# Two-layer graph attention with residual norms: a new order of work on TensorE, ScalarE and VectorE, and one predicated copy per group

**Trace summary.** The page is one execution under the profiler, slowest core; times in us unless marked ns, Lnnn a source line. Parts: engine busy times, 40 slices in busy tenths (PEclk is TensorE's granted clock), DMA queues, the critical chain, the costliest instruction groups (busy, mean ns, idle before and its releaser), DMA issues.

```text
span 1129.5 us, 16204 instructions
## 1 busy us (share of the span) xinstructions
PE 718.4 (64%) x3263; PEld 480.5 (43%) x3263; DVE 760.9 (67%) x4008; ACT 701.1 (62%) x2047; POOL 796.9 (71%) x803
## 2 busy tenths in 40 slices
PE   2377878777787777767734556565666566667630
PEld 1255656555565555555623455454552111112100
DVE  3677888877877878677774576676627866666650
ACT  0469899877887877788632443444446765555640
POOL 6777777777777777776007777777762777777775
PEclk9987988878878788787857787878857966665665
DMA  5357677666656766667207788978753332222210
GB/s 141 89 191 236 223 240 223 201 203 226 207 192 191 229 202 200 225 207 251 89 29 226 237 261 261 276 250 264 242 165 123 102 92 81 84 84 88 82 35 27
DMA packets 81840, 196.96 MB, mean 174 GB/s; under 512 B 19746, under 2 KB 21815, under 8 KB 81732
## 3 DMA queue, kind: packets, MB, share of 16 engines
q1 hardware_dynamic: 56558, 148.29, 40.9%
q0 software_dynamic: 25184, 47.65, 14.1%
HBM read 122.71 MB, written 77.22 MB: 177 GB/s over the span
## 4 chain that ended last, share of the span: by engine, by line
POOL 43%; issue 22%; DMA 13%; ACT 7%; DVE 7%; PE 5%; SPq 2%; POOLq 0%; ACTq 0%; DVEq 0%
POOL xs L438 22%; POOL h_res L438 13%; POOL out_dram L442 8%; DMA xs<-x_all,row_tab 5%; DMA out_dram<-yb,at_last 4%; ACT yb L642 3%; DMA h_res<-in_edge_attr 2%; ACT h_res L642 2%; DMA x_all<-h_res 2%; ACT node_out L642 1%; DMA h_res<-in_x,dst_tab 1%; PE psum L606 1%; DVE match L889 1%; DVE nst L1016 1%; PE psum L532 1%
## 5 line engine op out<-in xcount | busy, mean ns | idle before, releaser
L442 POOL DMA_INDIRECT out_dram<-yb,at_last x196 | 195.7, 998 | 83.5 <-issue 53.3
L438 POOL DMA_INDIRECT h_res<-in_x,dst_tab x196 | 207.0, 1056 | 59.7 <-issue 59.1
L438 POOL DMA_INDIRECT xs<-in_x,src_tab x196 | 200.6, 1024 | 61.6 <-issue 59.4
L438 POOL DMA_INDIRECT xs<-x_all,row_tab x196 | 188.0, 959 | 61.5 <-issue 55.5
L642 ACT ACTIVATE h_res<-node_in,shift,rstd 128x128 f32<-128x128 f32 (+1 forms) x392 | 155.7, 484 | 10.9 <-DMA x_all<-h_res 8.6
L642 ACT ACTIVATE yb<-psum,shift,rstd 128x128 f32<-128x128 f32 x196 | 73.8, 457 | 94.3 <-DMA out_dram<-yb,at_last 86.9
L740 ACT ACTIVATE xsT<-psum 128x512 f32<-128x512 f32 x49 | 29.2, 595 | 153.8 <-PE psum L606 153.8
L627 PE MATMUL psum<-node_out,ident_inv 128*128 128x512 f32 x98 | 77.2, 880 | 66.2 <-DVE node_out L1152 66.2
L1152 DVE SCALAR_TENSOR_TENSOR node_out<-node_out,same_prev,xsT 128x128 f32<-128x128 f32 x196 | 67.2, 343 | 71.9 <-ACT xsT L764 71.7
L606 PE MATMUL psum<-ident,xs 128*128 128x128 f32 x196 | 41.8, 351 | 98.3 <-DMA xs<-x_all,row_tab 98.0
L532 PE MATMUL psum<-xsT,h_res 128*128 128x512 f32 x98 | 79.2, 902 | 24.5 <-ACT h_res L693 24.3
(11 more groups left out here) (253 smaller groups left out, 1921.5 us busy)
## 6 DMA issues: line engine op xcount, KB each, us to landing
x1d_in<-x_all SPq DMA_DIRECT2D x98, 256.0 KB, 3.6
node_in<-in_x SPq DMA_DIRECT2D x48, 512.0 KB, 4.3
x_all<-h_res SPq DMA_DIRECT2D x48, 512.0 KB, 5.7
out_dram<-node_out SPq DMA_DIRECT2D x48, 512.0 KB, 3.3
x_all<-yb SPq DMA_DIRECT2D x49, 256.0 KB
src_b<-src_t SPq DMA_DIRECT2D x49, 256.0 KB, 6.7
node_in<-x_all SPq DMA_DIRECT2D x24, 512.0 KB, 8.3
h_res<-in_edge_attr SPq DMA_DIRECT2D x7, 784.0 KB
```

The costliest lines, as they stand in the source:

```text
L438: return pool.indirect_dma_start(out=to, out_offset=None, in_=table, in_offset=bass.IndirectOffsetOnAxis(ap=idx, axis=0))
L442: return pool.indirect_dma_start(out=table, out_offset=bass.IndirectOffsetOnAxis(ap=idx, axis=0), in_=rows, in_offset=None, bounds_check=l ...
```

**Starting point.**

| | before |
|---|---|
| median of 3 runs | 1124.32 us |
| profiled execution, its own time | 1131.25 us |
| span of its trace | 1129.5 us |
| busy: PE, DVE, ACT, POOL | 718.4, 760.9, 701.1, 796.9 us |
| indirect DMAs, POOL: x[dst], x[src], stage 2, scatter (196 each) | 1056, 1024, 959, 998 ns each |
| chain that ended last: POOL, "issue", DMA | 43%, 22%, 13% of the span |

**Task.**

```python
def gnn0(V, E, src, dst):                     # attention per edge, softmax per destination
    Q = (V[src] @ Wq + bq).reshape(-1, 8, 16)
    K = (V[dst] @ Wk + bk).reshape(-1, 8, 16)
    Vv = (V[dst] @ Wv + bv).reshape(-1, 8, 16)
    scores = einsum('ehd,ehd->eh', Q, K) / sqrt(16) + (E @ Wb + bb)
    ex = exp(scores - segment_max(scores, dst)[dst])
    alpha = ex / segment_sum(ex, dst)[dst]
    return segment_sum(alpha[..., None] * Vv, dst).reshape(N, 128) @ Wo + bo

def gnn1(x, W, a, src, dst):                  # one softmax over all edges
    h = x @ W
    att = softmax(leaky_relu((h @ a[:128])[src] + (h @ a[128:])[dst], 0.2))
    return segment_sum(att[:, None] * h[src], dst)

x = layernorm(x + gnn0(x, edge_attr_64, src, dst))
x = layernorm(x + gnn1(x, W1, a1, src, dst))
```

**Patch.** On each of the three engines the operations of a step are put in another order, and the later ones of a group move by one step (score from s-2 to s-3, the weighing by shares from s-3 to s-4, the residual sum from s-5 to s-6, the norm's apply from s-6 to b-6 with b = s-1, the store to s-8). Logarithm and exponential of the node norms are now taken a step later, at the start of ScalarE's list. The drain gets one step more, and the ring of x[dst] two slots more. The extremes of split segments are collected in chunks of 8 groups in place of 14 to 16. In stage 3 ScalarE weighs group s+1 between the norm's exponential and its apply, and four scaled additions of a tile on VectorE become one `copy_predicated` over the group's four tiles, with two additions after the last group.

```diff
-    DRAIN = 7
-    XS, XD, XDT, YB, NI, NX, NO, SB, XI = 4, 8, 4, 4, 3, 3, 2, 7, 4
+    DRAIN = 8
+    XS, XD, XDT, YB, NI, NX, NO, SB, XI = 4, 10, 4, 4, 3, 3, 2, 7, 4
-    CAPS = ((0, 16), (16, 32), (32, 46), (46, GROUPS))
+    CB = 8
+    CAPS = [(lo, min(lo + CB, GROUPS)) for lo in range(0, GROUPS, CB)]
...
 # TensorE, the list of a step s (stage 1)
-  hv_T(s-4)  s_mm(s-2)  q_mm, k_mm(s-1)  v_mm(s-3)  o_mm(s-4)  transposes xs, xd(s)
+  transposes xs, xd(s)  q_mm, k_mm(s-1)  o_mm(s-5)  v_mm(s-3)  hv_T(s-4)  s_mm(s-2)
-                if s == GROUPS + 2:          # the correction's steps, on all three engines
+                if s == GROUPS + 3:
 # TensorE, stage 2: the transposes of xs(s) now come ahead of the products with w1 of s-1
...
 # ScalarE, stage 1
-  hT(s-4)  yb apply(s-6)  qT(s-1)  node_x1(s-1)  exp(s-2)  node_out(s-1)  xsT, xdT(s)  Ln, Exp of norms(s)
+  hT(s-5)  Ln, Exp of norms(b)  xsT, xdT(s)  qT(s-1)  yb apply(b-6)  exp(s-3)  node_x1(b)  node_out(b)
...
 # VectorE, stage 1
-  ratio, shift(s-1)  run_sum(s-3)  yb(s-5)  inv(s-3)  score(s-2)  edge_mul(s-1)  share(s-3)  run_max(s-2)
-  bn_stats y(s-5)  fall(s-2)  node_in + bias(s)  args(s-2)  prodT(s-1)  edge_bias(s-1)  hv(s-3)
-  slot(s-2)  bn_stats node(s)  bn_aggr
+  run_sum(s-4)  prodT(s-2)  inv(s-4)  score(s-3)  yb(s-6)  share(s-4)  run_max(s-3)  edge_mul(s-2)  hv(s-4)
+  fall(s-3)  bn_stats y(s-6)  args(s-3)  ratio, shift(b)  node_in + bias(s)  edge_bias(s-2)
+  slot(s-3)  bn_stats node(s)  bn_aggr
...
 # ScalarE, stage 3
+            weigh(0)
             for s in range(GROUPS + 3):
-                if edge(s):
-                    wait(act, r_chain, (s - 1) * G)
-                    ... # four Copy of h_res by att into xa
-                    last.then_inc(xa_done, 1)
                 g = s - 3
                 if edge(g):
                     fn(rstd[:, g % 2, 0:G], logs[:, 0:G], ACT.Exp, scale=-0.5).then_inc(e_rstd, 1)
+                if edge(s + 1):
+                    weigh(s + 1)
+                if edge(g):
                     act.wait_ge(e_shift, g + 1)
...
 # VectorE, stage 3
-                        v.scalar_tensor_tensor(part[:, :], tile(agg[:, a % 2, :], t),
-                                               first_last[:, a * G + t:a * G + t + 1], part[:, :],
-                                               ALU.mult, ALU.add).then_inc(own_chain, 1)
+                        v.copy_predicated(part[:, :, :], ends_here[:, a * G:(a + 1) * G].unsqueeze(2)
+                                          .to_broadcast([P, G, D]),
+                                          agg[:, a % 2, :].rearrange("p (t d) -> p t d", t=G)).then_inc(own_chain, 1)
...
+            c.link(v.tensor_tensor(part[:, 0:2, :], part[:, 0:2, :], part[:, 2:4, :], ALU.add))
+            c.link(v.tensor_tensor(part[:, 0, :], part[:, 0, :], part[:, 1, :], ALU.add))
```

More of the change, by code:

```diff
@@ L174, in gnn_kernel @@
         share = sb("share", [P, G * H])
-        cap_part = sb("cap_part", [P, 2, 16 * H])
+        cap_part = sb("cap_part", [P, 2, CB * H])
         caps = sb("caps", [P, 2, H, len(CAPS)])
@@ L201, in gnn_kernel @@
         xa, agg = xsT, node_out[:, 0, :].rearrange("p (u w) -> p u w", u=2)
-        part = sb("part", [P, D])
+        part = dots[:, :].rearrange("p (t d) -> p t d", t=G)
+        ends_here = sb("ends_here", [P, TILES], i32)
         diag = sb("diag", [P, P])
@@ L375, in _ @@
                             .then_inc(out_stored[out_no(k) % NO], 16)
-                g = s - 6
+                g = s - 8
                 if edge(g):
@@ L512, in _ @@
                     tr(bank[6][0:H, 2 * P:3 * P], whole[:, :], ident[:, :]).then_inc(prep_pe, 1)
+                if edge(s):
+                    pe.wait_ge(got_src[s % XS], use(s, XS) * 16 * G)
+                    wait(pe, xs_turned, s)
+                    for t in range(G):
+                        tr(bank[0][:, t * P:(t + 1) * P], tile(xs[:, s % XS, :], t), ident[:, :])
+                    pe.wait_ge(got_dst[s % XD], use(s, XD) * 16 * G)
+                    wait(pe, xd_turned, s)
+                    for t in range(G):
+                        last = tr(bank[1][:, t * P:(t + 1) * P], tile(xd[:, s % XD, :], t), ident[:, :])
+                    last.then_inc(xT_done, 1)
+                g = s - 1
+                if edge(g):
+                    pe.wait_ge(xd_turned, g + 1)
+                    wait(pe, q_done, g)
+                    mm(bank[2], wq[:, :], xsT[:, g % 2, :], start=True, stop=True).then_inc(q_mm, 1)
+                    wait(pe, prod_done, g)
+                    mm(bank[3], wk[:, :], xdT[:, g % XDT, :], start=True, stop=True).then_inc(k_mm, 1)
+                g = s - 5
+                if edge(g):
+                    pe.wait_ge(hv_turned, g + 1)
+                    wait(pe, y_done, g)
+                    if g == 0:
+                        pe.wait_ge(prep_act, 3)
+                    add_bias(bank[6], 1)
+                    for t in range(G):
+                        last = mm(tile(bank[6], t), tile(hT[:, g % 2, :], t), wo[:, :], start=False, stop=t == G - 1)
+                    last.then_inc(o_mm, 1)
+                g = s - 3
+                if edge(g):
+                    wait(pe, hv_done, g)
+                    add_bias(bank[5], 0)
+                    for t in range(G):
+                        last = mm(tile(bank[5], t), tile(xdT[:, g % XDT, :], t), wv[:, :], start=False,
+                                  stop=t == G - 1)
+                    last.then_inc(v_mm, 1)
                 g = s - 4
@@ L592, in _ @@
             for s in range(GROUPS + 1):
+                if edge(s):
+                    pe.wait_ge(got_x1[s % XS], use(s, XS) * 16 * G)
+                    wait(pe, x1_turned, s - 1)
+                    for t in range(G):
+                        last = tr(bank[2 + s % 2][:, t * P:(t + 1) * P], tile(xs[:, s % XS, :], t), ident[:, :])
+                    last.then_inc(x1_T, 1)
                 g = s - 1
@@ L601, in _ @@
                     last.then_inc(h_mm, 1)
[L602 to L607, removed]
                 if s + LEAD < GROUPS:
@@ L646, in _ @@
             for s in range(STEPS):
-                g = s - 4
+                g = s - 5
                 if edge(g):
@@ L661, in _ @@
[L661 to L687, removed]
+                b = s - 1
@@ new lines, in _ @@
+                if 0 <= b < GROUPS + 6:
+                    act.wait_ge(var_done, b + 1)
+                    wait(act, shift_done, b - 1)
+                    wait(act, rstd_done, b)
+                    wait(act, x1_applied, min(b - 1, GROUPS))
+                    wait(act, y_applied, b - 7)
+                    fn(logs[:, 0:NR], nmv[:, b % 2, :, 1], ACT.Ln, bias=eps_cols[:, 0:1])
+                    fn(logs[:, NR:NR + ROWS], nmv[:, b % 2, G:NR, 1], ACT.Ln, bias=eps_cols[:, 1:2], scale=1.0 + EPS)\
+                        .then_inc(log_done, 1)
+                    logs_taken[0] += 1
+                    act.wait_ge(log_done, logs_taken[0])
+                    fn(dev[:, b % 2, :], logs[:, G:NR], ACT.Exp, scale=0.5)
+                    fn(rstd[:, b % 2, :], logs[:, :], ACT.Exp, scale=-0.5).then_inc(rstd_done, 1)
@@ new lines, in _ @@
+                if edge(g):
+                    act.wait_ge(q_mm, g + 1)
+                    wait(act, prod_done, g)
+                    fn(qT[:, 0, :], bank[2], ACT.Identity, bias=bcol[:, 0:1]).then_inc(q_done, 1)
+                b, u = s - 1, (s - 1) % 2
+                if 0 <= b < GROUPS + 6:
+                    act.wait_ge(shift_done, b + 1)
+                g = b - 6
+                if edge(g):
+                    scale_rows(yb[:, g % YB, :], yb[:, g % YB, :], P, G, rstd[:, u, :], shift[:, u, :])\
+                        .then_inc(y_applied, 1)
@@ new lines, in _ @@
+                g = s - 3
+                if edge(g):
+                    act.wait_ge(args_done, g + 1)
+                    wait(act, sum_done, g)
+                    fn(e5[:, :, :].rearrange("p k (h t) -> p k h t", t=G + 1)[:, :, :, 1:G + 1], args[:, :, :, :], ACT.Exp)\
+                        .then_inc(exp_w, 1)
+                k = b
+                if edge(k):
+                    n = parts(k)
+                    if k >= NX:
+                        act.wait_ge(x1_stored[k % NX], use(k - NX, NX) * 16)
+                        wait(act, out_applied, out_no(k - NX + 1))
+                    scale_rows(node_x1[0:n, k % NX, :], node_in[0:n, k % NI, :], n, ROWS,
+                               rstd[:, u, G:NR], shift[:, u, G:NR]).then_inc(x1_applied, 1)
+                    if not late(k):
+                        o = out_no(k)
+                        act.wait_ge(x1_applied, k + 1)
+                        if o >= NO:
+                            act.wait_ge(out_stored[o % NO], use(o - NO, NO) * 16)
+                        scale_rows(node_out[0:n, o % NO, :], node_x1[0:n, k % NX, :], n, ROWS, ratio[:, k, :], None)\
+                            .then_inc(out_applied, 1)
@@ L717, in _ @@
```

(145 more changed lines are left out.)

49 lines of the change are left out of this document (10 added, 39 removed).

**Outcome.** Run time went up by 1.9%.

The changed kernel takes 1148.67 us (median of 10 runs, 1144.49 to 1151.71) against 1127.59 us of the kernel before in its 10 runs (1123.7 to 1132.19): a ratio of 1.0187, 95% interval 1.0167 to 1.0208. It is slower, by about 21 us, and outside the predicted range of 1114 to 1138.

The account below looks back on a forecast made before the run. The prediction took GpSimd's issuing to bound all three stages. To 1124.3 us it added +2 us for the drain, about 0 ahead of the first scatter and +1 us for collisions: 1127 us, range 1114 to 1138.

Parts of the forecast that it names:

- slower as the likelier side: Whole kernel: chance 0.45 of slower by over 0.2%, 0.32 of faster by over 0.2%, 0.23 of within 0.2%.
- the bound on GpSimd: All three stages: GpSimd's issuing bounds them, so reordering other engines gives nothing in the steady stretches, only in two gaps.
- +1 us for collisions between VectorE and GpSimd: Gathers and scatters: allowance for VectorE's bias addition and predicated copy lengthening them, +1 us with a spread of several.
- +2 us for the drain: Drain behind stage 1, 56.74 us: an added step, less a removed stall and some microseconds from earlier transposes, net +2 us.
- The gap ahead of the first scatter stays as it is: The 24.1 us before the first scatter: ScalarE weighs a group before the apply, VectorE has less to do, about 0.
- The predicated copy may collide with the scatters at 0.1 us a group: Scatters: the copy may collide with them as well; 0.1 us a group would be 5 us.
- one step of 7.8 us: Drain behind stage 1: the cost of the step the change adds, 7.8 us, mostly VectorE's own work.
- a stall of 3.43 us: Start of that drain step: a stall of 3.43 us that the earlier logarithms should remove.
- an earlier start of TensorE's transposes: Drain behind stage 1: transposes now lead TensorE's list, saving some microseconds.
- The addition to the node rows moves against the gathers, with no sure sign: Gathers: VectorE's bias addition of 1.22 us lengthens one it meets by about 0.8 us; the new order shifts it.
- the strongest gain: Fewer gathers collide with the addition, 0.15 us less in 49 steps, 7 us; with a shorter drain, about 1115 us.

**Why the prediction was wrong.**

Forecast were 1127 us, between 1114 and 1138, with slower as the likelier side; measured were 1148.67 us, 1.0187 of the time before. The direction was right, and so was the bound on GpSimd. Two terms of the sum were mis-sized: +1 us for collisions between VectorE and GpSimd, and +2 us for the drain.

**GpSimd sets the pace of all three stages: right.** In both kernels it waits for nothing but its own 0.3 us between issues, except in the two gaps and twice for about 2 us. When gathers were made 9.7 us longer in the kernel before, by cutting the bias addition in eight, the whole took 9.8 us longer.

**The gap ahead of the first scatter stays as it is: right**, 24.1 and 23.6 us.

**The predicated copy may collide with the scatters at 0.1 us a group, and +1 us was entered for all collisions: the right mechanism, far too small. This is the main cause of the measured loss.** The scatters take 1077 ns in place of 998, 15.4 us over 196 of them, or 0.31 us a group. With four scaled additions back in the copy's place and all the rest of the change kept, the kernel took 1132.96 us, 1.0034 of the time before, in place of 1148.67 and 1.0187; with the copy alone put into the kernel before it took 1139.99 us, 1.0099. I had read from the trace that a gather is held while a long VectorE instruction runs, and had a new instruction over 128x512 in the stage where GpSimd issues without a pause; what I did not work out is that such a collision repeats. In 43 of 49 groups the same scatter begins in the copy, and it takes about 0.26 us more; another scatter of nearly every group then begins in a running-sum addition (0.34 us on VectorE, adding up rows along a segment, in both kernels) and takes 0.16 us more. In this stage a collision was not a matter of chance that averages out: by the waits, engine order and buffers tie VectorE's list to the scatters.

**The drain grows by 2 us: wrong in size, +19.4 us.** I set one step of 7.8 us against a stall of 3.43 us, in which VectorE waits for ScalarE's norms, and an earlier start of TensorE's transposes. Neither saving came. The transposes of the last group ran 16 us earlier (523.15 for 539.12 us), but because the gathers ended 17 us earlier; they wait for the last gather to land. The wait for the norms is still 2.87 us: their logarithms come first in ScalarE's list, but of a step later. The drain has one more step, of 9.3 us, and step 50, its second, takes 16.4 us in place of 7.8: ScalarE's last node rows delay TensorE's first product, and TensorE's last products, the row searches for stage 2, delay VectorE by 6.15 us in one wait. With these row searches one step later VectorE's step fell to 9.0 us and the gap from 76.2 to 68.8 us; the kernel took 1144.04 us (1.0125), with an interval that touches that of the changed kernel. That the added step costs its 9.3 us is read from the timeline; it was not tried alone.

**The addition to the node rows moves against the gathers, with no sure sign: the gathers' stretch came out at -17.3 us.** The addition holds 47 gathers for about 35 us in all in the kernel before, and 39 for about 18 us in the changed one. I had named 7 us as the strongest gain. This is a real gain of the new order, and the longer drain gives it back; that the two nearly cancel was not forecast, so the small cost of the reordering without the copy lies near the forecast by luck. Part of the gain can be read: a held gather gets free about 0.12 us sooner before the end of the addition, and more often the addition falls between the starts of two gathers. Why the new place is the better one was not tested.

So the reordering without the copy costs little (1.0034 of the time before, with the additions back), and the loss is the copy: fewer VectorE instructions, 35.4 us of copies for 196 additions of 0.34 us, on an engine that had time to spare, paid for on the one that had none.

**What to carry to other kernels.**

Where GpSimd's indirect DMAs set the pace, judge a VectorE instruction first by whether it holds them up, and only then by its own time: here one instruction of 0.7 us in place of four of 0.34 us saved VectorE time and cost 15 us. When operations are moved between steps of a pipeline, go through the drain by itself, engine by engine, because an order that suits the steady stretch can put the one product that another engine waits for at the end of a list. And split a small difference into stretches before explaining it: here -17, +19 and +15 us looked like one moderate loss.

**What the runs showed of the hardware.**

A gather that begins during the 128x1024 addition to the node rows ends later by about what is left of it. In the kernel before it is just what is left for 41 of 47 gathers (1.75 us in place of 0.94, 0.81 longer, with 0.79 left). In the changed kernel it is 0.12 to 0.13 us less than what is left for 32 of 33, as here, 0.40 longer with 0.53 left:

```profile
299.60 1.22 DVE L1005 TENSOR_TENSOR node_in<-node_in,h_res 128x1024 f32<-128x1024 f32 x1
300.29 1.34 POOL L440 DMA_INDIRECT xs<-in_x,src_tab  x1 [0.30 <-issue]
300.73 0.41 DVE L1011 TENSOR_REDUCE edge_bias<-h_res 128x4 f32<-128x256 f32 x1
```

In the changed kernel a reduction follows the addition (L1011), in the kernel before another `tensor_tensor` with two inputs. That the follower makes the difference fits, but was not tested.

A scatter loses 0.16 us less than what is left of the copy: 0.26 us more with 0.42 left, and in the kernel before with the copy alone 0.41 more with 0.57 left and 0.71 more with 0.87 left. The last of these began 0.15 us ahead of the copy; scatters that began 0.35 us or more ahead of it kept 0.98 us. Short instructions hold a scatter too: 45 scatters of the changed kernel begin in a running-sum addition of 0.34 us and take 0.16 us more on average.

The Trainium skill, page "SBUF — State Buffer", section "SBUF: two separate sides", says that VectorE and GpSimd share a pair of SBUF ports as an exclusive lock held for a whole instruction, and that a VectorE instruction with two SBUF inputs takes it against a GpSimd one that reads SBUF. The traces agree as far as they go: the addition, in either kind, and the copy have two SBUF inputs and hold the indirect DMAs, while 58 gathers of the kernel before began, with 0.2 us or more left, during VectorE instructions of 0.66 to 0.69 us with one input in PSUM, and none of them was longer.

Two things were unexpected. Written as a `scalar_tensor_tensor` the addition held the gathers for about 32 us in place of about 35, so the kind makes little difference here. And cutting an instruction up helped only once: four copies back to back let a scatter pass, eight additions back to back held a gather to the end of the last. Gather against scatter is not all of it, because an addition and the copy behind it held a scatter through both (1.67 to 1.70 us). What lets a scatter pass between copies stays open.
